# Last stage: the second layer of the feed-forward as three products on rounded parts

## The diff under test

`fc2` and the hidden activations `hT` are each split into a rounded part (high, in the type fp32r) and a rest (low). Once at the start of the stage ScalarE rounds the weights and GpSimd takes the rest. For each group ScalarE rounds the hidden blocks 0 to 2, VectorE the blocks 3 to 5; GpSimd takes the rests of the blocks 0 to 3, VectorE those of 4 and 5. For each tile TensorE multiplies the six high blocks by high and low weights side by side (384 columns), then the six low blocks by the high weights (192 columns). VectorE adds the two halves of the sum in two additions in place of one. The rounding of block 3 stands in VectorE's order before the normalisation of the next group, those of 4 and 5 and their rests behind it; the first two rests stand in GpSimd's order before the power that the normalisation needs.

```diff
--- before.py
+++ after.py
@@ -1790,6 +1790,9 @@
 
 def last_phase(nc, w, h5_dram, bits_dram, h4_dram, out_dram):
 
+    BY_ACT, BY_POOL = 3, 4
+    BY_DVE = KM - BY_POOL
+
     with ExitStack() as ctx:
         mem = Memory(nc, ctx, "last")
         h5 = w["group_x"]
@@ -1805,6 +1808,9 @@
         xn = mem.sb("xn", [P, TILES, DIM])
         xT = mem.sb("xT", [P, 3, GROUP], F32R)
         hT = mem.sb("hT", [P, KM, GROUP])
+        hT_high = mem.sb("hT_high", [P, KM, GROUP], F32R)
+        hT_low = mem.sb("hT_low", [P, KM, GROUP], F32R)
+        fc2_pair = mem.sb("fc2_pair", [P, KM, 2, DIM], F32R)
         ffb = mem.sb("ffb", [P, 2, DIM])
         out = mem.sb("out", [P, TILES, DIM])
         outT = mem.sb("outT", [HALF, 2, GROUP])
@@ -1826,8 +1832,10 @@
         xt_high = mem.sem("xt_high")
         xt_ready = mem.sem("xt_ready")
         hidden, gelued = mem.sem("hidden"), mem.sem("gelued")
+        fc2_high, fc2_split = mem.sem("fc2_high"), mem.sem("fc2_split")
+        h_high, h_low, h_low_last = mem.sem("h_high"), mem.sem("h_low"), mem.sem("h_low_last")
         summed = mem.sem("summed")
-        biased = mem.sem("biased")
+        half_biased, biased = mem.sem("half_biased"), mem.sem("biased")
         out_ready = mem.sem("out_ready")
         o_turned, ot_ready = mem.sem("o_turned"), mem.sem("ot_ready")
         downed, down_ready = mem.sem("downed"), mem.sem("down_ready")
@@ -1872,8 +1880,19 @@
 
                 def second(i, t):
                     wait(pe, biased, TILES * (i - 2) + t - 1)
-                    layer(pe, ps_f[t % 2][:, 0:DIM], [hT[:, k, span(t, P)] for k in range(KM)],
-                          [w["fc2"][:, k, :] for k in range(KM)]).then_inc(summed, 1)
+                    for k in range(KM):
+                        if t == 0:
+                            wait(pe, h_high, KM * (i - 2) + k + 1)
+                        pe.matmul(ps_f[t % 2][:, 0:2 * DIM], hT_high[:, k, span(t, P)],
+                                  fc2_pair[:, k, :, :].rearrange("p a n -> p (a n)"), start=(k == 0), stop=False)
+                    for k in range(KM):
+                        if t == 0 and k < BY_POOL:
+                            wait(pe, h_low, BY_POOL * (i - 2) + k + 1)
+                        elif t == 0:
+                            wait(pe, h_low_last, BY_DVE * (i - 2) + k - BY_POOL + 1)
+                        last = pe.matmul(ps_f[t % 2][:, 0:DIM], hT_low[:, k, span(t, P)], fc2_pair[:, k, 0, :],
+                                         start=False, stop=(k == KM - 1))
+                    last.then_inc(summed, 1)
 
                 def turn(i, active):
                     if active(2):
@@ -1890,7 +1909,8 @@
                         wait(pe, xt_ready, 2 * (i - 1) if not isinstance(i, int) else 2 * min(i - 1, GROUPS))
                         transposes(out, ps_t, o_turned)
                     if active(2):
-                        wait(pe, gelued, KM * (i - 1))
+                        if isinstance(i, int) and i == 2:
+                            pe.wait_ge(fc2_split, 1)
                         second(i, 0)
                     if active(1):
                         wait(pe, normed, i)
@@ -1930,13 +1950,23 @@
 
             @block.scalar
             def _(act):
+                act.activation(fc2_pair[:, :, 0, :], w["fc2"][:, :, :], ACT.Copy).then_inc(fc2_high, 1)
+
                 def turn(i, active):
                     if active(2):
                         for k in range(KM):
                             wait(act, hidden, KM * (i - 2) + k + 1)
-                            wait(act, summed, TILES * (i - 2))
+                            if k < BY_POOL:
+                                wait(act, h_low, BY_POOL * (i - 3) + k + 1)
+                            else:
+                                wait(act, h_low_last, BY_DVE * (i - 3) + k - BY_POOL + 1)
                             act.activation(hT[:, k, :], ps_h[k % 2][:, :], ACT.Gelu,
                                            bias=w["ffn_shift"][:, FC1_COL + k:FC1_COL + k + 1]).then_inc(gelued, 1)
+                            if k == 0:
+                                wait(act, summed, TILES * (i - 2))
+                            if k < BY_ACT:
+                                act.wait_ge(gelued, KM * (i - 2) + k + 1)
+                                act.activation(hT_high[:, k, :], hT[:, k, :], ACT.Copy).then_inc(h_high, 1)
                     if active(3):
                         for c in range(2):
                             wait(act, o_turned, 2 * (i - 3) + c + 1)
@@ -1959,11 +1989,24 @@
             def _(pool):
                 pool.memset(power[:, :], -0.5).then_inc(const_set, 1)
                 pool.wait_ge(const_set, 1)
+                pool.wait_ge(fc2_high, 1)
+                pool.tensor_tensor(fc2_pair[:, :, 1, :], w["fc2"][:, :, :], fc2_pair[:, :, 0, :].bitcast(F32),
+                                   ALU.subtract).then_inc(fc2_split, 1)
+
+                def low(i, k):
+                    wait(pool, h_high, KM * (i - 2) + k + 1)
+                    pool.tensor_tensor(hT_low[:, k, :], hT[:, k, :], hT_high[:, k, :].bitcast(F32), ALU.subtract).then_inc(h_low, 1)
 
                 def turn(i, active):
+                    if active(2):
+                        low(i, 0)
+                        low(i, 1)
                     if active(1):
                         wait(pool, varied, i)
                         pool.tensor_tensor(rstd[:, :], vare[:, :], power[:, :], ALU.pow).then_inc(rooted, 1)
+                    if active(2):
+                        for k in range(2, BY_POOL):
+                            low(i, k)
                     if active(3):
                         wait(pool, s_loaded, 32 * (i - 2))
                         wait(pool, out_ready, TILES * (i - 2))
@@ -1974,10 +2017,16 @@
 
             @block.vector
             def _(dve):
+                def high(i, k):
+                    wait(dve, gelued, KM * (i - 2) + k + 1)
+                    dve.tensor_copy(hT_high[:, k, :], hT[:, k, :]).then_inc(h_high, 1)
+
                 def add_bits(i, t):
                     n = TILES * (i - 2) + t + 1
                     wait(dve, summed, n)
-                    dve.tensor_tensor(ffb[:, t % 2, :], ps_f[t % 2][:, 0:DIM], w["fc2_b"][:, :], ALU.add).then_inc(biased, 1)
+                    dve.tensor_tensor(ffb[:, t % 2, :], ps_f[t % 2][:, DIM:2 * DIM], w["fc2_b"][:, :], ALU.add).then_inc(half_biased, 1)
+                    wait(dve, half_biased, n)
+                    dve.tensor_tensor(ffb[:, t % 2, :], ps_f[t % 2][:, 0:DIM], ffb[:, t % 2, :], ALU.add).then_inc(biased, 1)
                     wait(dve, biased, n)
                     if t == 0:
                         wait(dve, r_loaded, 32 * (i - 1))
@@ -1997,12 +2046,24 @@
                             dve.bn_aggr(mv[:, t, :], stats[:, t, :]).then_inc(measured, 1)
                         wait(dve, measured, TILES * i)
                         dve.tensor_scalar(vare[:, :], mv[:, :, 1], EPS, None, ALU.add).then_inc(varied, 1)
+                    if active(2):
+                        wait(dve, summed, TILES * (i - 2))
+                        for k in range(BY_ACT, BY_POOL):
+                            high(i, k)
+                    if active(1):
                         wait(dve, rooted, i)
                         wait(dve, turned, 2 * (i - 1))
                         for t in range(TILES):
                             last = dve.tensor_scalar(xn[:, t, :], h5[:, t, :], mv[:, t, 0:1], rstd[:, t:t + 1],
                                                      ALU.subtract, ALU.mult)
                         last.then_inc(normed, 1)
+                    if active(2):
+                        for k in range(BY_POOL, KM):
+                            high(i, k)
+                        for k in range(BY_POOL, KM):
+                            dve.wait_ge(h_high, KM * (i - 2) + k + 1)
+                            dve.tensor_tensor(hT_low[:, k, :], hT[:, k, :], hT_high[:, k, :].bitcast(F32),
+                                              ALU.subtract).then_inc(h_low_last, 1)
                     if active(3):
                         wait(dve, s_loaded, 32 * (i - 2))
                         for t in range(TILES):
```

## What the kernel has to compute

```python
def _ln(x, g, b):
    m = jnp.mean(x, axis=-1, keepdims=True)
    v = jnp.var(x, axis=-1, keepdims=True)
    return (x - m) / jnp.sqrt(v + EPS) * g + b
...
xf = _ln(h, ln2_g, ln2_b)
ff = _gelu(xf @ fc1_w.T + fc1_b) @ fc2_w.T + fc2_b
out = h + bits[:, :, 1:2] * ff
down = jnp.einsum('bnd,krd->bknr', out, lra_down)
up = jnp.einsum('bknr,kdr->bknd', down, lra_up)
sel = jax.nn.one_hot(indices, 3, dtype=x.dtype)
out = out + jnp.einsum('bknd,bnk->bnd', up, sel)
```

## Baseline

| what | value |
|---|---|
| time, median of 3 runs | 1153.92 us (1147.58 to 1154.11) |
| time of the profiled execution | 1143.55 us |
| span of the profiled execution | 1141.8 us |
| TensorE matmul busy | 1075.7 us, 94% |
| VectorE busy | 745.6 us, 65% |
| ScalarE busy | 591.9 us, 52% |
| GpSimd busy | 497.1 us, 44% |
| fc2 matmuls of the last stage, busy | 67.0 us, 384 of 328 ns |
| fc1 matmuls of the last stage (high weights), busy | 51.0 us, 144 of 399 ns |
| granted TensorE clock in the last stage, 985 to 1128 us | 1.00 |

### Profiler output for the unedited kernel

How to read it: one execution, slowest core, us unless ns; L and a number is a source line. 1 busy time by engine, 2 the same in 40 slices (tenths; PEclk the granted TensorE clock), 3 DMA queues, 4 the chain that set the end, 5 groups by cost and what they waited for, 6 DMA issues and landing times. The chain is left out here.

```text
span 1141.8 us, 28181 instructions
## 1 busy us (share of the span) xinstructions
PE 1075.7 (94%) x10524; PEld 908.6 (80%) x10524; DVE 745.6 (65%) x1585; ACT 591.9 (52%) x1065; POOL 497.1 (44%) x703
## 2 busy tenths in 40 slices
PE   6999998999998999997999987998999989999997
PEld 5988897878887888884777776755788868899987
DVE  4667775378887587764777765862888864445533
ACT  0333233278786456545777755753788843322231
POOL 3456655267776311215666651211777750210110
PEclk8999999799999999999999999999999999999999
DMA  9743342113331111100000003861232311322321
GB/s 251 188 160 106 96 136 85 42 57 100 105 93 51 42 36 55 55 28 1 3 3 2 3 3 105 255 206 49 70 116 86 100 44 55 82 63 56 75 67 42
DMA packets 99899, 90.56 MB, mean 79 GB/s; under 512 B 19142, under 2 KB 93449, under 8 KB 98762
## 3 DMA queue, kind: packets, MB, share of 16 engines
q1 hardware_dynamic: 93386, 82.73, 24.8%
q10 hardware_dynamic: 6400, 6.29, 1.6%
HBM read 54.26 MB, written 34.73 MB: 78 GB/s over the span
## 5 line engine op out<-in xcount | busy, mean ns | idle before, releaser
L224 PE MATMUL patch_ps_patch<-front_patch_w,patch_raw 128*128 128x192 f32 x384 | 66.8, 332 | 10.2 <-DMA patch_raw<-in_patches 10.2
L224 PEld LDWEIGHTS patch_ps_patch<-front_patch_w,patch_raw 128*128 128x128 f32 x384 | 64.2, 194 | 11.1 <-DMA patch_raw<-in_patches 8.0
L527 POOL TENSOR_TENSOR patch_hT_low<-patch_hT,patch_hT_high 128x512 fp32r<-128x512 f32 x48 | 65.6, 1385 | 14.3 <-DVE patch_hT_high L575 14.1
L224 PE MATMUL last_ps_f<-weights_fc,last_hT 128*128 128x192 f32 x384 | 67.0, 328 | 0.8 <-ACT last_hT L1938 0.8
L224 PEld LDWEIGHTS last_ps_f<-weights_fc,last_hT 128*128 128x128 f32 x384 | 62.2, 190 | 2.6 <-ACT last_hT L1938 1.7
L1938 ACT ACTIVATE last_hT<-last_ps_h,weights_ffn_shift 128x512 f32<-128x512 f32 x48 | 33.1, 690 | 57.6 <-PE last_ps_h L270 57.6
L1966 POOL TENSOR_TENSOR last_rstd<-last_vare,last_power 128x4 f32<-128x4 f32 x8 | 8.1, 1013 | 122.9 <-DVE last_vare L1999 122.9
L886 POOL TENSOR_TENSOR tok_probs<-tok_probs,tok_rtotal 128x768 f32<-128x768 f32 x32 | 47.1, 1471 | 26.8 <-DVE tok_rtotal L937 26.2
L886 POOL TENSOR_TENSOR ffn_probs<-ffn_probs,ffn_rtotal 128x768 f32<-128x768 f32 x32 | 47.1, 1472 | 26.6 <-DVE ffn_rtotal L937 26.5
L497 ACT ACTIVATE patch_hT<-patch_ps_h,weights_ff_b 128x512 f32<-128x512 f32 x48 | 33.1, 690 | 48.7 <-PE patch_ps_h L270 42.6
L1422 POOL TENSOR_TENSOR mlp_x2b<-weights_group_x,weights_ff_b 128x192 f32<-128x192 f32 x32 | 19.1, 600 | 83.4 <-DVE mlp_h L1478 83.4
(11 more groups left out here) (318 smaller groups left out, 3365.6 us busy)
## 6 DMA issues: line engine op xcount, KB each, us to landing
patch_raw<-in_patches SPq DMA_DIRECT2D x8, 1536.0 KB, 7.9
scratch_y<-front_yT ACTq DMA_DIRECT2D x16, 384.0 KB, 8.3
weights_part_xs<-scratch_y SPq DMA_DIRECT2D x16, 384.0 KB, 3.5
scratch_zn<-router_znT SPq DMA_DIRECT2D x16, 384.0 KB, 3.6
weights_part_xs<-scratch_zn SPq DMA_DIRECT2D x16, 384.0 KB, 3.5
ffn_res<-scratch_zb SPq DMA_DIRECT2D x16, 200.0 KB, 2.7
scratch_x<-patch_x SPq DMA_DIRECT2D x8, 384.0 KB, 3.0
tok_res<-scratch_x SPq DMA_DIRECT2D x16, 192.0 KB, 2.6
```

The source lines that it names most:

```text
L224: last = pe.matmul(out, a, b, start=(n == 0), stop=(n == len(lhs) - 1))
L527: pool.tensor_tensor(hT_low[:, k, :], hT[:, k % HRING, :], hT_high[:, k, :].bitcast(F32), ALU.subtract).then_inc(h_low, 1)
```

## Expected

TensorE was taken to bound the last stage; each turn loses 3.2 us, regains 0.6, adds 0.3, about 2.9 less hidden waits, say 2.5. Seven turns add 17.5 us; forecast 1171 us, range 1157 to 1187.

## Measured

New time over old: 1.0338, so slower.

| what | before | after |
|---|---|---|
| time, median | 1150.75 us (1140.41 to 1154.11, 4 runs) | 1187.2 us (1179.03 to 1188.82, 4 runs) |
| ratio after / before, 95% interval | | 1.0338 [1.0287, 1.0389] |
| span of the profiled execution | 1141.8 us | 1187.0 us |
| start of the last stage in it | 941.76 us | 953.68 us |
| last stage, from there to the end | 200.0 us | 233.3 us |

The change made the kernel 3.4% slower. The length of a turn is the distance between the first fc1 products of two turns, the median of the six after the first. The last stage grew by 33.3 us. The other 11.9 us between the two profiled executions arose ahead of it, in code that is the same in both: from 507 to 640 us the granted clock was 1.00 in the profile before and 0.90 in the profile after.

What follows compares the result with a forecast made beforehand.

Steps and rivals of the forecast that it cites:

- the price of one turn: Last stage: each turn that normalises a group grows by about 2.9 us, less what other waits hide, say 2.5 us.
- the late first tile: First tile of each turn, waiting for VectorE's last rest, ends near 1072.1 us, not 1068.9: 3.2 us lost.
- the other tiles: The other three tiles of each turn on TensorE give back 0.6 us.
- the second addition: A second addition for each tile delays VectorE's sums by perhaps 0.3 us at the turn's end.
- slide under other waits: Part of the turn's 2.9 us growth was to hide behind other waits, leaving say 2.5 us.
- the last turn: The eighth turn of the last stage, which normalises no group, loses little.
- The three products save 0.19 us a tile: Second layer on TensorE: 1.73 us a tile in place of 1.92 us, 6 us saved over 32 tiles.
- The order of VectorE's list and the power: Rounding block 3 after the fourth GELU, and two GpSimd rests before the power, move normalisation from 1063.34 to about 1066.1 us.
- Seven of eight turns pay: Seven turns of the last stage normalise a group and grow by 2.5 us each, 17.5 us together.
- The strongest way to the other side: VectorE finishes its list before TensorE's high products; only the 6 us saving remains, 1148 us; no separate chance given.

## Review

### Why the prediction was wrong

The prediction said slower, 1171 us with a range of 1157 to 1187; the kernel takes 1187.2 us. The direction and the place were right, the size was half: 17.5 us were forecast and the last stage grew by 33.3 us.

The step that failed is the price of one turn: 2.5 us were forecast (3.2 for the late first tile, less 0.6 for the other tiles, plus 0.3 for the second addition, less 0.4 that was to slide under other waits), and 4.34 us were measured. Of the 1.8 us between them 1.0 lies in the transposes and low-rank products behind the stall, which ran at a lower clock, a term that was put at nothing; 0.4 is what was to slide and did not; 0.3 is a first tile that ends 3.5 us late and not 3.2, and 0.1 the second addition. The splitting of the weights at the start, put at nothing, and the last turn, put at little, cost 4.6 us more.

The main cause of the slowdown: VectorE's normalisation stands still for as long as a GpSimd instruction runs, and the change put rests of 1.3 us on GpSimd, two of them beside it. The base, GpSimd's sum for the output (`last_base`), ran beside it already before. The normalisation took 4.57 us instead of 2.78, VectorE's roundings behind it came late, and TensorE stood for 2.60 us in every such turn and ran at a lower clock afterwards. With the four rests of a turn cut to 4 of 512 columns, and all order and waits kept, the last stage took 208.8 us instead of 233.3, 24.5 of the 33.3 us less, the stall was 0.47 us, and the kernel took 1157.46 us. With the rests in full but the normalisation in a form that does not stop, its four instructions took 0.47 us each beside them.

Point by point:

- *The three products save 0.19 us a tile, 1.92 less 1.73.* Right in kind and nearly in size. The 1.92 us was the row of the weight loads of one tile, and the 1.73 us came from the earlier stage. Two tiles one behind the other took 3.90 us before and 3.58 us after, 0.16 us a tile less; with the products alone, without the separate rounding and rests of the hidden activations, the kernel took 0.9959 of the time before.
- *The first tile of each turn ends 3.2 us late, for it waits for VectorE.* Right in place: transposes and first tile took 6.19 us in place of 3.07, 3.12 more. Its parts were not as told. The normalisation was taken at its old 2.8 us and took 4.57, since it now meets two rests and the base where it met the base alone; the two roundings were taken at 0.84 us each, a mean of another stage, and took 0.75 us together, since GpSimd had become idle by then. These two errors, 1.8 us too little and 0.9 us too much, and a start that came 0.4 us sooner than told nearly cancel, so the 3.2 us was near by luck: with the rests cut short, and order and waits kept, only 0.9 us of it was left (3.95 us in place of 3.07).
- *The order of VectorE's list and the power (`last_rstd`, GpSimd's part of the normalisation) behind two rests set the start.* The start was right, 7.1 us into the turn forecast and 6.7 measured, but order is not what costs: with the normalisation put ahead of VectorE's rounding and the power ahead of GpSimd's rests the stage took 236.1 us, no less than 233.3.
- *Nothing was said of TensorE's clock.* This is the largest term that was missing. After the stall of 2.60 us the granted clock fell for part of the next windows, to means of 0.72 and 0.75. With the stall filled by nine idle products it stayed at 1.00, the transposes and low-rank products behind the first tile took 3.50 us instead of 4.66, and each turn was 1.3 us shorter, the stage 7.8 us.
- *Nothing was said of fc1.* Three copies between the GELUs on ScalarE release the banks of the hidden blocks later: the six blocks took 7.36 us instead of 6.99. They took 7.36 us too with the rests cut short, and 7.06 us with roundings and rests gone and the products kept. The copies were used to date the fourth GELU and not to date TensorE's next block.
- *The second addition costs perhaps 0.3 us at the turn's end.* Measured 0.39 us in the last products; right. With the products and this addition alone it was 0.40 us.
- *Of 2.9 us some slides under other waits, say 2.5 us.* This step failed: nothing slid. TensorE was busy through the whole turn before, 125.00 of the 125.00 us from 985 to 1110, so each delay was added in full, and the parts of the turn sum to 4.34 us.
- *Seven of eight turns pay, the last loses little.* The seven turns that normalise a group grew together from 154.8 to 183.5 us, 28.8 us. The last turn and the end behind it added 3.1 us, more than little. The start of the stage up to its first fc1 product added 1.5 us, 9.9 in place of 8.5: there GpSimd splits the weights for 2.62 us ahead of the power, and VectorE's instruction on 128x4 elements beside it took 1.70 us instead of 0.17.
- *The strongest way to the other side, VectorE being done before TensorE has finished the high products, 1148 us.* It did not come about: TensorE waited 2.60 us for a rounded block. Even with the rests cut short TensorE still waited 0.47 us for a rounded block in a turn.

The Trainium skill, "SBUF — State Buffer", section "Who interferes with whom", says that VectorE's copies, casts and `tensor_scalar` can run in a mode that takes a port pair shared with GpSimd, and that the one that comes second then "fully blocks" for the whole instruction of the other; this trace agrees, with lengths of 1.24, 1.34 and 1.85 us that end with GpSimd's instructions, and 0.37 us with GpSimd idle. The same section of the Trainium skill exempts the form of `tensor_scalar` that also writes its running value; the trace agrees, with 0.47 us beside the full rests. That section of the Trainium skill also has a VectorE instruction with two inputs in SBUF contend with a GpSimd instruction that reads SBUF; this agrees with the run in which the order was changed, where such a subtraction took 2.30 us beside the base and the next one, with GpSimd idle, 0.68 us.

What stays open: with the rests cut short the stage keeps 8.8 us over the kernel before. The seven turns hold 4.7 us of it, and how these divide between the copies on ScalarE and VectorE's longer list no run separates. The start up to the first fc1 product holds 3.8 us, of which only 1.5 us are in the changed kernel; that run fills the rests with zeros there, and TensorE's clock fell to 0.62 behind a wait of 3.71 us.

### What to carry to other kernels

Before work is moved to GpSimd, look at what VectorE runs at that time: a VectorE instruction whose longest time in a trace is five times its median, 1907 against 379 ns here, and which ends with a GpSimd instruction, already shows a stop. Here it stopped again for each of the two rests that were added beside it. A wait put into a stream of matmuls is to be priced with the clock behind it, here 1.3 us on top of a stall of 2.6 us. Where the bounding engine is busy without a gap, as it was here, add up every delay in full and let nothing slide under other waits.

### What the runs showed of the hardware

Two things had not been expected. A VectorE instruction on 128x4 elements, 0.17 us alone, took 1.30 us beside a GpSimd subtraction that had started 0.03 us ahead of it, and ended with it; at the start of the stage it took 1.70 us and ended with a subtraction of 2.62 us. And nine more products of 512 columns in each of seven turns made the kernel faster: 1169.76 us against 1187.2, of which 7.8 us show in the last stage and the rest ahead of it, at a granted clock of 1.00 instead of 0.94 over a turn.
